# Attention probabilities turned in row tiles of 64 and 34 queries, into two banks, eight blocks a group

### What does this kernel compute?

```python
q = jnp.einsum('bsc,oc->bso', x, Wq).reshape(b, s, H, KD).transpose(0, 2, 1, 3)
k = jnp.einsum('bsc,oc->bos', x, Wk)
v = jnp.einsum('bsc,oc->bos', x, Wv).reshape(b, s, KD)
scores = jnp.einsum('bhsd,bdt->bhst', q, k) * scale
attn = jax.nn.softmax(scores, axis=-1)
ctx = jnp.einsum('bhst,btd->bhsd', attn, v)
```

### Which lines change?

Before, a call of `turn_probs` turned four blocks of 98x98 into one of two banks (1 and 6), which took turns; VectorE copied bank 1, ScalarE bank 6, 392 elements a partition each. Now a call turns eight blocks (four heads, both halves of the tokens). Each block is turned in two parts, by the rows of `prob`: rows 0 to 63 into bank 1 (8 x 64 columns), rows 64 to 97 into bank 6 (8 x 34 columns). TensorE's instructions for this double from 256 to 512 a core. ScalarE copies bank 1 (512 elements a partition) and VectorE bank 6 (272), 32 copies each a core as before. A group waits for both copies of the group before it. The fixed order of the steps is new on all engines; its lists, long in the diff, are cut here to one place of TensorE's and one of ScalarE's.

```diff
-            PT_BANK = (1, 6)
-
-            def turn_probs(j, u, k):
-                c, tc, hh = u % 2, k % 2, k // 2
-                t = 4 * u + k
-                if k % 2 == 0:
-                    pe.wait_ge(S["exp_done"], 16 * j + 4 * u + 2 * hh + 2)
-                at_least(pe, S["pt_act" if t % 2 else "pt_dve"], 8 * j + t // 2)
+            def turn_probs(j, u, hh):
+                c = u % 2
+                pe.wait_ge(S["exp_done"], 16 * j + 4 * u + 2 * hh + 2)
+                for copied in ("pt_act", "pt_dve"):
+                    at_least(pe, S[copied], 8 * j + 2 * u + hh)
                 p = prob[c][0:CH, :].rearrange("p (n t) -> p n t", n=HEADS)
-                for q in range(4):
-                    last = nc.tensor.transpose(bank[PT_BANK[t % 2]][0:CH, q * CH:(q + 1) * CH],
-                                               p[:, 4 * hh + q, tc * CH:(tc + 1) * CH], ident[0:CH, 0:CH])
-                last.then_inc(S["pt_ready"], 1)
+                for tc in range(2):
+                    for q in range(4):
+                        for b, r in ((1, slice(0, C)), (6, slice(C, CH))):
+                            n = r.stop - r.start
+                            last = nc.tensor.transpose(bank[b][0:CH, (4 * tc + q) * n:(4 * tc + q + 1) * n],
+                                                       p[r, 4 * hh + q, tc * CH:(tc + 1) * CH], ident[r, r])
+                            if tc == 1 and q == 3:
+                                last.then_inc(S["pt_ready"], 1)
...
 # ScalarE
-            def store_probs(j, u, k):
-                c, q = u % 2, 2 + k // 2
-                if k == 1:
+            def store_probs(j, u, hh):
+                c = u % 2
+                if hh == 0:
                     at_least(act, S["pv_ready"], 4 * j + u - 1)
-                act.wait_ge(S["pt_ready"], 16 * j + 4 * u + k + 1)
-                nc.scalar.activation(prob_t[c][0:CH, q * 4 * CH:(q + 1) * 4 * CH], bank[6][0:CH, 0:4 * CH],
+                act.wait_ge(S["pt_ready"], 16 * j + 4 * u + 2 * hh + 2)
+                o = prob_t[c][0:CH, :].rearrange("p (k h q t) -> p k h q t", k=2, h=2, q=4)[:, :, hh, :, 0:C]
+                nc.scalar.activation(o, bank[1][0:CH, :].rearrange("p (k q t) -> p k q t", k=2, q=4),
                                      ACT.Copy).then_inc(S["pt_act"], 1)
...
 # VectorE
-            def store_probs(j, u, k):
-                c, q = u % 2, k // 2
-                if k == 0:
+            def store_probs(j, u, hh):
+                c, n = u % 2, CH - C
+                if hh == 0:
                     at_least(dve, S["pv_ready"], 4 * j + u - 1)
-                dve.wait_ge(S["pt_ready"], 16 * j + 4 * u + k + 1)
-                V.tensor_copy(prob_t[c][0:CH, q * 4 * CH:(q + 1) * 4 * CH],
-                              bank[1][0:CH, 0:4 * CH]).then_inc(S["pt_dve"], 1)
+                dve.wait_ge(S["pt_ready"], 16 * j + 4 * u + 2 * hh + 2)
+                o = prob_t[c][0:CH, :].rearrange("p (k h q t) -> p k h q t", k=2, h=2, q=4)[:, :, hh, :, C:CH]
+                V.tensor_copy(o, bank[6][0:CH, 0:8 * n].rearrange("p (k q t) -> p k q t", k=2, q=4)).then_inc(S["pt_dve"], 1)
...
 # TensorE's order, one place
-                    (scores, 1, 7), (g_mm, 2, 1), (turn_probs, 1, 2, 3), (turn_probs, 1, 3, 0), (turn_ctx, 1, 1),
-                    (turn_probs, 1, 3, 1), (scores, 2, 0), (weigh_v, 1, 2), (scores, 2, 1), (turn_probs, 1, 3, 2),
+                    (g_mm, 2, 1), (scores, 1, 7), (turn_probs, 1, 2, 1), (scores, 2, 0), (turn_a, 3), (turn_ctx, 1, 1),
+                    (turn_probs, 1, 3, 0), (scores, 2, 1), (weigh_v, 1, 2), (turn_probs, 1, 3, 1), (scores, 2, 2),
...
 # ScalarE's order, one place
-                    (exps, 1, 3, 0), (exps, 1, 3, 1), (store_probs, 1, 2, 1), (store_g, 2, 1), (store_g, 2, 2),
+                    (store_g, 2, 0), (store_g, 2, 1), (exps, 1, 3, 1), (store_probs, 1, 2, 0), (store_g, 2, 2),
```

More of the change, by code:

```diff
@@ L410, in _ @@
             for step, *at in (
[L411 to L419, removed]
+                    (first_x, 0, 0), (load, "tok"), (first_x, 0, 1), (first_x, 0, 2), (load, "attn"), (load, "setup"),
+                    (first_x, 1, 0), (write_v, 0), (next_x, 2), (read_v, 0, 0), (read_v, 0, 1), (next_x, 3),
+                    (write_ctx, 0, 0), (write_v, 1), (load, "experts"), (write_ctx, 0, 1), (read_ctx, 0, 0), (write_v, 2),
+                    (write_ctx, 0, 2), (read_v, 1, 0), (write_ctx, 0, 3), (read_v, 1, 1), (read_ctx, 0, 1), (read_v, 2, 0),
+                    (write_ctx, 1, 0), (write_ctx, 1, 1), (write_ctx, 1, 2), (load, "late"), (read_ctx, 1, 0),
+                    (write_ctx, 1, 3), (write_ctx, 2, 0), (read_v, 2, 1), (read_ctx, 1, 1), (write_v, 3),
+                    (write_ctx, 2, 1), (write_ctx, 2, 2), (read_v, 3, 0), (write_ctx, 2, 3), (read_ctx, 2, 0),
+                    (read_ctx, 2, 1), (read_v, 3, 1), (write_ctx, 3, 0), (write_ctx, 3, 1), (write_ctx, 3, 2),
+                    (write_ctx, 3, 3), (write_comb, 0), (read_ctx, 3, 0), (read_ctx, 3, 1), (spread_comb, 0),
                     (write_comb, 1), (spread_comb, 1), (write_comb, 2), (spread_comb, 2), (write_comb, 3),
@@ L996, in _ @@
[L996 to L1005, removed]
@@ new lines, in _ @@
+                    (unread, 0), (unread, 0), (unread, 0), (unread, 0), (tok_part, 0, 0, 2), (tok_part, 0, 2, 4),
+                    (tok_part, 0, 4, 6), (unread, 0), (unread, 0), (h0_turn, 0), (unread, 0), (setup_a,), (unread, 0),
+                    (unread, 0), (unread, 0), (unread, 0), (setup_biases,), (turn_a, 0), (unread, 0), (setup_wqk,),
+                    (g_mm, 0, 0), (v_mm, 0), (setup_kqv,), (g_mm, 0, 1), (tok_part, 1, 0, 2), (scores, 0, 0),
+                    (scores, 0, 1), (setup_u, 0), (tok_part, 1, 2, 4), (tok_part, 1, 4, 6), (scores, 0, 2),
@@ new lines, in _ @@
+                    (turn_probs, 0, 0, 0), (setup_u, 1), (h0_turn, 1), (scores, 0, 3), (turn_probs, 0, 0, 1), (setup_u, 2),
+                    (scores, 0, 4), (setup_u, 3), (turn_probs, 0, 1, 0), (scores, 0, 5), (turn_a, 1), (weigh_v, 0, 0),
+                    (v_mm, 1), (turn_probs, 0, 1, 1), (g_mm, 1, 0), (scores, 0, 6), (turn_probs, 0, 2, 0), (g_mm, 1, 1),
+                    (turn_ctx, 0, 0), (tok_part, 2, 0, 2), (tok_part, 2, 2, 4), (tok_part, 2, 4, 6), (weigh_v, 0, 1),
+                    (scores, 0, 7), (turn_probs, 0, 2, 1), (scores, 1, 0), (turn_ctx, 0, 1), (h0_turn, 2),
@@ new lines, in _ @@
+                    (turn_probs, 0, 3, 0), (scores, 1, 1), (weigh_v, 0, 2), (scores, 1, 2), (turn_probs, 0, 3, 1),
+                    (scores, 1, 3), (turn_probs, 1, 0, 0), (turn_ctx, 0, 2), (turn_a, 2), (turn_probs, 1, 0, 1),
+                    (scores, 1, 4), (v_mm, 2), (weigh_v, 0, 3), (tok_part, 3, 0, 2), (tok_part, 3, 2, 4), (turn_ctx, 0, 3),
+                    (turn_probs, 1, 1, 0), (scores, 1, 5), (tok_part, 3, 4, 6), (weigh_v, 1, 0), (turn_probs, 1, 1, 1),
+                    (h0_turn, 3), (turn_ctx, 1, 0), (scores, 1, 6), (g_mm, 2, 0), (weigh_v, 1, 1), (turn_probs, 1, 2, 0),
@@ new lines, in _ @@
+                    (out_proj, 0, 0), (out_proj, 0, 1), (out_proj, 0, 2), (turn_ctx, 2, 0), (turn_probs, 2, 2, 1),
+                    (scores, 2, 7), (scores, 3, 0), (turn_probs, 2, 3, 0), (out_proj, 0, 3), (weigh_v, 2, 1),
+                    (scores, 3, 1), (h1_turn, 0), (turn_ctx, 2, 1), (turn_probs, 2, 3, 1), (scores, 3, 2), (weigh_v, 2, 2),
+                    (out_proj, 1, 0), (turn_probs, 3, 0, 0), (scores, 3, 3), (scores, 3, 4), (turn_ctx, 2, 2),
+                    (out_proj, 1, 1), (out_proj, 1, 2), (out_proj, 1, 3), (weigh_v, 2, 3), (turn_probs, 3, 0, 1),
@@ new lines, in _ @@
+                    (scores, 3, 5), (turn_ctx, 2, 3), (h1_turn, 1), (turn_probs, 3, 1, 0), (weigh_v, 3, 0),
+                    (turn_probs, 3, 1, 1), (turn_ctx, 3, 0), (scores, 3, 6), (turn_probs, 3, 2, 0), (weigh_v, 3, 1),
+                    (turn_probs, 3, 2, 1), (scores, 3, 7), (turn_ctx, 3, 1), (turn_probs, 3, 3, 0), (weigh_v, 3, 2),
+                    (turn_xm, 0), (turn_probs, 3, 3, 1), (turn_ctx, 3, 2), (gate_mm, 0), (out_proj, 2, 0), (weigh_v, 3, 3),
+                    (out_proj, 2, 1), (turn_ctx, 3, 3), (out_proj, 2, 2), (out_proj, 2, 3), (turn_gate, 0), (ff1, 0, 0),
@@ new lines, in _ @@
+                    (turn_xm, 1), (ff1, 0, 1), (h1_turn, 2), (ff1, 0, 2), (ff1, 0, 3), (gate_mm, 1), (ff1, 0, 4),
+                    (ff2, 0, 0), (ff2, 0, 1), (out_proj, 3, 0), (out_proj, 3, 1), (out_proj, 3, 2), (out_proj, 3, 3),
+                    (ff1, 0, 5), (h1_turn, 3), (ff1, 0, 6), (turn_gate, 1), (ff1, 0, 7), (ff2, 0, 2), (ff2, 0, 3),
+                    (turn_xm, 2), (ff1, 1, 0), (moe_out, 0), (ff1, 1, 1), (ff1, 1, 2), (ff1, 1, 3), (ff1, 1, 4),
+                    (turn_l1, 0), (ff1, 1, 5), (gate_mm, 2), (ff1, 1, 6), (l1_k, 0), (ff1, 1, 7), (ff2, 1, 0), (ff2, 1, 1),
@@ new lines, in _ @@
+                    (ff2, 1, 2), (ff2, 1, 3), (l1_kt, 0), (turn_gate, 2), (ff1, 2, 0), (l1_g, 0), (ff1, 2, 1),
```

(63 more changed lines are left out.)

221 lines of the change are left out of this document (64 added, 157 removed).

### Where does the old version spend its time?

The page is one execution under the profiler, slowest core; times in us unless marked ns, Lnnn a source line. Parts: engine busy times, 40 slices in busy tenths (PEclk is TensorE's granted clock), DMA queues, the critical chain, the costliest instruction groups (busy, mean ns, idle before and its releaser), DMA issues.

```text
span 238.8 us, 5292 instructions; the slowest of 8 cores (237.5 to 238.8 us)
## 1 busy us (share of the span) xinstructions
PE 232.6 (97%) x1846; PEld 174.0 (73%) x1846; DVE 168.1 (70%) x581; ACT 151.3 (63%) x462; POOL 66.9 (28%) x96
## 2 busy tenths in 40 slices
...
GB/s 132 306 200 53 174 5 21 220 152 230 213 46 38 160 46 42 118 50 101 45 127 111 142 61 137 0 8 133 1 40 101 0 0 3 1 3 0 17 4 50
DMA packets 12954, 19.65 MB, mean 82 GB/s; under 512 B 2488, under 2 KB 10336, under 8 KB 12416
## 3 DMA queue, kind: packets, MB, share of 16 engines
...
## 4 chain that ended last, share of the span: by engine, by line
PE 90%; DMA 5%; DVE 3%; issue 1%; ACT 1%; SPq 0%; DVEq 0%; ACTq 0%
PE bank L545 70%; PE bank L687 10%; PE bank L635 3%; DMA x_px<-comb_scratch 3%; PE bank L711 3%; DMA comb_scratch<-comb_t 2%; PE bank L941 1%; PE bank L820 1%; PE bank L767 0%; DVE x_px L1555 0%; PE bank L627 0%; DVE x3b L1265 0%; DVE x L1265 0%; PE bank L840 0%; DVE ctx_sb L1265 0%
## 5 line engine op out<-in xcount | busy, mean ns | idle before, releaser
L1076 ACT ACTIVATE prob<-bank,nmax 98x196 f32<-98x196 f32 x128 | 52.8, 432 | 9.9 <-DVE nmax L1391 8.3
L1391 DVE TENSOR_REDUCE nmax<-bank 98x2 f32<-98x392 f32 x64 | 33.7, 555 | 8.1 <-PE bank L545 8.0
L687 PE MATMUL bank<-pack_tok,prob 98*98 98x98 f32 x256 | 28.9, 252 | 0.2
L545 PE MATMUL bank<-x_a,g_sb 64*98 64x196 f32 x256 | 28.0, 343 | 0.1
L687 PEld LDWEIGHTS bank<-pack_tok,prob 98*98 98x98 f32 x256 | 22.2, 127 | 7.9 <-issue 5.6
L1076 ACT ACTIVATION_READ_ACCUMULATOR prob<-bank,nmax 98x1 f32 x128 | 27.4, 214 | 0.0
L545 PEld LDWEIGHTS bank<-x_a,g_sb 64*98 64x98 f32 x256 | 19.1, 161 | 9.2 <-issue 8.3
L545 PE MATMUL bank<-prob_t,v_tok 98*64 98x392 f32 x128 | 24.4, 500 | 0.3 <-DVE ctx_sb L1265 0.2
L545 PE MATMUL bank<-x_in,w_hi 128*128 128x392 f32 x64 | 24.4, 382 | 0.1
L1130 ACT ACTIVATE hid<-bank,pack_late 128x392 f32<-128x392 f32 x32 | 17.0, 583 | 8.4 <-PE bank L545 8.3
L545 PE MATMUL bank<-x_in,w_lo 128*128 128x392 f32 x64 | 21.7, 340 | 0.0
...
## 6 DMA issues: line engine op xcount, KB each, us to landing
...
```

What stands on the lines that cost most here:

```text
L545: return nc.tensor.matmul(o, l, r, start=start, stop=stop)
L687: last = nc.tensor.transpose(bank[PT_BANK[t % 2]][0:CH, q * CH:(q + 1) * CH], p[:, 4 * hh + q, tc * CH:(tc + 1) * CH], ident[0:CH, 0:CH])
L1076: last = nc.scalar.activation(prob[c][0:CH, n * TOK:(n + 1) * TOK], bank[b][0:CH, i * TOK:(i + 1) * TOK], ACT.Exp, bias=nmax[c][:, n:n + 1 ...
L1391: V.tensor_reduce(nmax[c][:, n:n + 3:2], bank[slot_banks("q", j, s // 2)[k % 2]][0:CH, 0:PAIR].rearrange("p (n t) -> p n t", n=2), AX_X, A ...
```

### How fast was the old version?

| | before |
|---|---|
| median time of 3 runs | 240.11 us (240.1 to 240.94) |
| profiled execution, its time | 240.62 us |
| its span on the slowest core | 238.8 us |
| TensorE matmul (PE) busy | 232.6 us, 97% of the span |
| TensorE weight load (PEld) busy | 174.0 us, 73% |
| VectorE (DVE) busy | 168.1 us, 70% |
| ScalarE (ACT) busy | 151.3 us, 63% |
| GpSimd (POOL) busy | 66.9 us, 28% |
| chain that ended last | PE 90%, DMA 5%, DVE 3%, issue 1%, ACT 1% |

### What happened to the run time?

Slower: a run takes 1.0% more time than it did.

| | before | after |
|---|---|---|
| median time, 14 runs each | 240.43 us | 243.41 us |
| ratio, 95% interval | | 1.0103 [1.0071, 1.0136] |
| profiled execution, its time | 240.62 us | 241.78 us |
| its span on the slowest core | 238.8 us | 239.9 us |
| PE busy | 232.6 us | 227.7 us |

The change made the kernel slower by about 1.0%. The ratio leaves out two of the 14 executions, which the median of 243.41 us still holds: one of 267.82 us with four cores of a die at a granted clock of 0.82 to 0.88, left out of all that follows as are its like of other kernels (the median of the other 13 is 242.69 us), and one of 245.66 us with two cores at 0.986, which stays among the 13.

The account below looks back on a forecast made before the run. TensorE was taken to bound the attention, so its time for the turns decides as long as the copies keep up. 3.3 us saved less 1 us of new waits gave 237.8 us, with 8 chances in 10 for 234 to 242 us.

Parts of the forecast that it names:

- The bottleneck: In the attention, TensorE is the limit: from 50 to 80 us busy for 29.94 of 30.00 us at full clock.
- the overlap of the tiles: In the attention's turns, a block's matmuls on two row tiles overlap, as the setup's row-tiled products do.
- The rival: Turns: the two tiles' loads run one after the other, 174 ns a pair, adding 15.6 us; slower had chance 0.21.
- The size of the tiles' gain: TensorE's turns: a pair takes 92 to 106 ns instead of 113, saving 1.8 to 5.4 us over 256 blocks.
- The copies: Turn copies: ScalarE's grow 0.1 us each, 3 us in all; VectorE's save about as much or more.
- the sum: Whole kernel: 3.3 us saved by the turns less 1 us of new waits, giving 237.8 us.
- The term for the waits: Attention: each group of turns must wait for both copies of the banks, about 1 us of new waits.
- The slack of ScalarE and VectorE: Attention, 50 to 80 us: VectorE busy 23.69 us, ScalarE 22.61; ScalarE has slack for its longer copies.

Follow-up runs that it names:

- repeat: The changed kernel itself, unaltered, run again beside two other kernels on the same chip against the kernel before: 242.20 us, ratio 1.0056.

### Why was the prediction wrong?

The forecast was 237.8 us; measured were 243.41 us against 240.43, a ratio of 1.0103 [1.0071, 1.0136].

**The main cause.** The new order of steps that the groups of eight came with costs more than the row tiles save, and on some cores TensorE's clock falls to half for about 3.4 us early in the attention. With everything of the change but the tiles, whole 98x98 blocks in the new order, the kernel took 245.95 us where it had been 240.58: plus 5.4 us. With the tiles, in executions where no single core's clock fell, 242.04 us: minus 3.9 us (4.5 us by a repeat, 241.04 against 240.20 us before; each from three to five executions of a kernel in the new order). The falls, in 8 of 13 executions, raise the mean from 241.97 to 243.27 us: plus 1.3 us.

**The bottleneck was right, and so was the overlap of the tiles.** TensorE was the limit of the attention, 29.94 busy of 30.00 us, and two row tiles of 64 and 34 rows do load and turn side by side: together the 512 turns are busy for 20.2 us, against 28.9 us for 256 before. The rival, loads one after the other for 256 us in all, did not come. The Trainium skill, page "TensorE: Matmul & The Clock Gate", section "Part 3: Packing small matmuls — row/col tiling", says that a weight load overlaps with matmuls in flight when its row group differs. By that rule the trace agrees: loads of 98 columns have means of 123 and 125 ns, and a pair holds TensorE for 69 ns (0.55 us for eight).

**The size of the tiles' gain was too small.** 92 to 106 ns a pair were forecast, from row-tiled products of the setup scaled by columns. The union of the turns gives 79 ns, start to start gives 69 ns against 96. The saving was 7 to 8 us of TensorE's time, not 1.8 to 5.4: 32 groups at 0.22 us each are 7.0 us, and with the new order on both sides the last turn came 3.9 us earlier while idle time grew by 3.85 us.

**The copies were right.** ScalarE's went from 506 to 615 ns (0.1 us more each was said), VectorE's from 560 to 433 ns.

**The step that failed: the sum, 3.3 us saved less 1 us of waits, has no term for the new order of the steps.** It was put at nothing without a reason, and with whole blocks it costs 5.4 us. By the dates of the median core, 0.9 us of that lies in the attention, 0.9 us between the last turn and the first expert product, and 2.3 us behind; 1.3 us is not placed. The change's lists differ to the end of the program, though the work there doesn't (but for 22 filler products in place of 25). The kernel before, with its own attention and only the later stages in the new order, took 242.73 us against 240.58: 2.2 us lost. The experts' products end 2.5 us earlier there, and the last pair's MLP products start 1.5 us later; so early work seems to be exchanged for the last pair's chain. Which wait of that chain ends last was not isolated.

**The term for the waits was too small as well, and it meant another wait.** "I take about 1 us of new waits" had no row behind it. TensorE's idle time in the attention went from 0.68 to 5.16 us. The new order alone, with whole blocks, has only 1.31 us; the rest came with the faster turns. The forecast looked at turns that wait for both copies, but those waits are small (0.2 us put down to a copy). The largest are scores that wait for ScalarE's exponentials to free their banks (2.4 us in 8 waits). ScalarE, 0.8 busy from 50 to 80 us after the change, has become part of the chain that ends last, with 12% where it had 1%. The slack of ScalarE and VectorE had been read as a mean over 30 us; what counts for a TensorE without slack is each date at which a bank comes free.

**In the attention the two wrong sizes nearly cancelled.** First turn to last turn is 2.9 us shorter (95.7 to 92.8 us, medians of eight cores), where 2.3 us were forecast for the whole. That this comes close is luck: the tiles saved more than was said and the waits ate more.

**Nor was the clock priced.** The forecast took the full clock of before for granted. When the first four groups were turned whole and all else of the new attention was kept, with the old later stages, no core fell in 10 executions, where at least one had fallen in each of 10. The time was 241.28 us (1.0026 of the kernel before) where it had been 242.13 (1.0048); the intervals of the two overlap, and the four groups then take longer (first turn to last turn 93.1 us for 92.7).

**What stays open.** Why the time from the last turn to the first expert product grew by 0.9 us, and why a core that has not fallen takes 238.9 us in the median over all executions (238.5 us in the repeat) against 237.8 before: the dates of the profiled execution (238.4 against 238.2 us) show only a small part of that. The first loads, which the new order issues with the images ahead of the weights, may have a share; the first turn starts between 26.4 and 28.0 us in the profiled execution, between 26.5 and 27.3 us in the repeat's, and between 26.4 and 27.6 us before. And whether row tiles in an order found for this attention alone, with the old later stages, whole blocks at the start and the old first loads, would beat 240.4 us: the attention's order of this change with the old later stages and whole blocks at the start took 241.28 us, against 240.20.
